# Writing out the twelve looped turns of TensorE's feed-forward program

**Profile.** How to read it: one execution, slowest core, us unless ns; L and a number is a source line. 1 busy time by engine, 2 the same in 40 slices (tenths; PEclk the granted TensorE clock), 3 DMA queues, 4 the chain that set the end, 5 groups by cost and what they waited for, 6 DMA issues and landing times.

```text
span 428.7 us, 23970 instructions
## 1 busy us (share of the span) xinstructions
PE 382.5 (89%) x10125; PEld 330.8 (77%) x10125; DVE 349.6 (82%) x763; ACT 287.5 (67%) x439; POOL 140.3 (33%) x158
## 2 busy tenths in 40 slices
PE   1787799799999999897898899999999999999775
PEld 1566688688888888685787788888888888888664
DVE  6987788789898998545989699999999999999811
ACT  3668677678887887527767567766677666776531
POOL 8457577878898886300000000000000000000000
PEclk9999999999999999759999999999999999999995
DMA  6964699745654200005564655676555775657640
GB/s 171 365 235 152 189 381 342 249 149 189 202 194 149 73 1 2 2 2 146 174 175 131 209 154 198 158 224 206 152 202 162 220 217 145 199 161 223 206 129 7
DMA packets 63761, 73.39 MB, mean 171 GB/s; under 512 B 41192, under 2 KB 52200, under 8 KB 63720
## 3 DMA queue, kind: packets, MB, share of 16 engines
q1 hardware_dynamic: 63720, 72.81, 54.7%
HBM read 62.52 MB, written 10.27 MB: 170 GB/s over the span
## 4 chain that ended last, share of the span: by engine, by line
PE 70%; ACT 12%; issue 6%; DVE 3%; ACTq 0%; DVEq 0%
PE ps L1425 7%; PE ps L1452 6%; PE ps L1441 6%; PE ps L1234 6%; PE ps L1495 5%; PE ps L1463 4%; ACT v_sb L714 4%; PE ps L1389 3%; PE ps L1398 3%; ACT pf L613 3%; PE ps L1512 3%; PE ps L1400 3%; PE ps L1399 3%; PE ps L1267 2%; PE ps L1281 2%
## 5 line engine op out<-in xcount | busy, mean ns | idle before, releaser
L560 POOL TENSOR_TENSOR y_all<-y_all,x_all x15 | 6.8, 457 | 213.0 <-ACT y_all L735 213.0
L493 POOL TENSOR_TENSOR nat<-ctxf_all,nat 128x640 f16<-128x640 f32 x32 | 54.6, 1708 | 24.0 <-ACT nat L602 23.9
L499 POOL TENSOR_TENSOR p<-pf,p 128x672 f16<-128x672 f32 x32 | 55.0, 1719 | 21.3 <-ACT p L616 21.1
L1234 PE MATMUL ps<-ident,nat 128*128 128x128 f16 x768 | 56.6, 223 | 5.0 <-DVE ctxT L879 2.8
L1234 PEld LDWEIGHTS ps<-ident,nat 128*128 128x128 f16 x768 | 45.1, 99 | 7.6 <-issue 6.1
L602 ACT CAST nat<-ctxf_all 128x1536 f16<-128x1536 f32 x32 | 47.5, 1483 | 4.0 <-DMA ctxf_all<-in_ctx_dram 2.6
L879 DVE COPY ctxT<-ps 128x1024 f16<-128x1024 f16 x64 | 42.4, 682 | 2.7 <-PE ps L1234 2.7
L1400 PE MATMUL ps<-xn,mT 128*128 128x112 f16 x256 | 39.8, 213 | 1.1 <-issue 1.1
L1398 PE MATMUL ps<-xn,mT 128*128 128x112 f16 x256 | 40.1, 214 | 0.0
L1399 PE MATMUL ps<-xn,mT 128*128 128x112 f16 x256 | 39.9, 213 | 0.0
L613 ACT ACTIVATE pf<-ps 128x672 f32<-128x672 f32 x32 | 23.7, 741 | 24.0 <-PE ps L1267 24.0
(11 more groups left out here) (175 smaller groups left out, 1164.5 us busy)
## 6 DMA issues: line engine op xcount, KB each, us to landing
ctxf_all<-in_ctx_dram SPq DMA_DIRECT2D x32, 704.0 KB
ctxf_all<-dv_dram SPq DMA_DIRECT2D x16, 952.0 KB, 4.9
ctxf_all<-dm_dram SPq DMA_DIRECT2D x16, 896.0 KB, 4.7
ctxf_all<-pj_dram SPq DMA_DIRECT2D x16, 256.0 KB, 4.7
pj_dram<-ctxf_all SPq DMA_DIRECT2D x16, 224.0 KB, 2.9
ctxf_all<-in_ctx_dram SPq DMA_DIRECT2D x32, 46.0 KB
dv_dram<-e_sb SPq DMA_DIRECT2D x2, 512.0 KB, 4.8
dm_dram<-e_sb SPq DMA_DIRECT2D x2, 512.0 KB, 5.6
```

What stands on the lines that cost most here:

```text
L493: pool.tensor_tensor(nat[k][:, 1, 7 * C:], ctxf[k][:, 7 * C:], nat[k][:, 0, 7 * C:], ALU.subtract).then_inc(natlo2, 1)
L499: pool.tensor_tensor(p16[:, 1, :, b, 0:S], pf[b][:, :, :], p16[:, 0, :, b, 0:S], ALU.subtract).then_inc(plo, 1)
L1234: last = pe.transpose(ps[:, (3 * b + c) % 2, :].bitcast(F16)[:, P * (j % 8):P * (j % 8) + P], nat[k][:, j // TK, C * (j % TK):C * (j % TK) ...
```

**Old kernel.**

| what | before |
|---|---|
| time, median of 3 runs | 433.28 us (433.08 to 435.15) |
| the profiled execution's own time | 430.87 us |
| its span in the trace | 428.7 us |
| PE busy in the span | 382.5 us (89%) |
| DVE, ACT, POOL busy | 349.6 us, 287.5 us, 140.3 us |
| chain that ended last, by engine | PE 70%, ACT 12%, issue 6%, DVE 3% |
| packets that load instructions, whole run | 30 (0.49 MB) and 11 (0.09 MB) |

**Computes.**

```python
def ffn(x, Wq, Wk, Wv, Ws, Wd, Wo):
    q = einsum('btc,hdc->bhtd', x, Wq)
    k = einsum('btc,hdc->bhtd', x, Wk)
    w, sel = top_k(einsum('btc,hec->bthe', x, Ws), 2)
    mix_v = einsum('bthk,bthke->bthe', sigmoid(w), one_hot(sel, E))
    v = einsum('bthe,bted->bhtd', mix_v, einsum('btc,edc->bted', x, Wv))
    probs = softmax(einsum('bhid,bhjd->bhij', q * scale, k), axis=-1)
    attn = einsum('bhij,bhjd->bihd', probs, v)
    _, sel_o = top_k(einsum('btc,hec->bthe', x, Wd), 2)
    mask_o = one_hot(sel_o, E).sum(axis=3)
    return einsum('bthe,bthd,efd->bthf', mask_o, attn, Wo).sum(axis=2)
x = x + cross_attention(layernorm(x), ctx)
x = x + ffn(layernorm(x))
```

**Patch.** The loop over turns 2 to 13 on PE becomes a loop of Python, so that each turn stands as its own instructions in PE's program, with constants where the register was. The loops of DVE and ACT stay.

```diff
             for i in range(0, 2):
                 iteration(i)
-            with pe.Fori(2, NP - 2) as i:
-                iteration(i)
-            for i in range(NP - 2, NP + 1):
+            for i in range(2, NP + 1):
                 iteration(i)
```

**Estimate beforehand.** The prediction took PE to bound the feed-forward part and to wait for unloaded code in written-out turns: 433.3 + 22 - 3 = 452.3 us. It predicted 452 us, between 440 and 462 us, with 0.90 for slower by over 0.5%.

**Effect.** Run time went up by 5.6%.

| what | before | written out |
|---|---|---|
| time, median of 4 runs each | 433.18 us (429.97 to 435.15) | 463.02 us (455.17 to 463.80) |
| ratio to the kernel before | | 1.056 (95% interval 1.0448 to 1.0673) |
| the profiled execution's own time | 430.87 us | 455.17 us |
| its span | 428.7 us | 453.3 us |
| PE busy | 382.5 us | 390.1 us |

The runs of the written-out kernel scatter, and the ratio is taken over those within 1.5% of the fastest alone (three of its six: 455.17, 455.88 and 460.29 us), so it is lower than the quotient of the two medians; it stands for 1.056 x 433.2 = 457 us.

What follows compares the result with a forecast made beforehand.

Steps and rivals of the forecast that it cites:

- PE sets the pace of the feed-forward part: Feed-forward loop: PE is busy 13.21 of 13.40 us a turn, so whatever holds PE up moves the end by as much.
- the jump of the loop is worth nothing: Seam between looped turns on PE: the chain shows no gap there, so removing the jump gains almost nothing.
- The prediction's sum: PE's turns 3 to 13 become like turns 1 and 2: 11 x 2.0 = 22 us, some 33 more packets.
- the 2 us taken off for a program that is loaded further ahead in a long straight run: PE's written-out turns: about 2 us less, in case a long straight run lets the loading get further ahead.
- The other term taken off, 1 us for the loop's entry and exit: Ends of PE's loop: about 1 us less, for the stalls at the loop's entry and exit.
- the full sum: Whole kernel: 433.3 + 22 us, before the 3 us were taken off.
- The rival of the prediction: Stalls come from several engines loading code at pipeline start; PE keeps 13.4 us a turn, 432.5 us; within 0.5% got 0.06.

**Why the prediction was right, and where it was off.**

The main cause of the measured outcome: PE runs out of program. Each written-out turn is code that PE has not loaded, and it loads it in packets of 1.05 MB / 64 = 16 KB, about three for a turn, later than PE needs them. With all turns written out, ten turns loaded 32 packets where ten looped turns loaded one, and they took 154.72 us in place of 133.80. When the loop was cut into six loops of two passes, the first passes took 14.2 to 21.2 us and the second passes 13.36 to 13.40 us in one and the same execution. That is the direct evidence: same instructions, same registers, loaded or not. It is not the missing jump either: with two turns in the body of the loop, the second turn of a body is entered without a jump, and in passes that loaded nothing it took 13.40 us.

- That PE sets the pace of the feed-forward part, so that its stalls move the end: right. A looped turn has PE busy for 13.21 of 13.40 us, and the 20.9 us added to ten turns make up most of the 453.3 - 428.7 = 24.6 us between the spans.
- That the jump of the loop is worth nothing: right as far as the traces show. Second passes of the loop are at 13.40 us with the jump in them, and none of the written-out turns 3 to 13 was shorter than 13.58 us.
- The prediction's sum was eleven turns at 2.0 us, 22 us, with about 33 more packets at 0.7 us. Measured: 34 more packets; ten of the turns cost 20.9 us and the eleventh, turn 13, took 14.37 us in place of 13.36, which makes 21.9 us; for each of the 31 packets more in the ten turns that is 20.9 / 31 = 0.67 us. The agreement is in part luck, because the 21.9 us hold about 3 us of a term that the sum left out, the clock: behind stalls of 2.25 and 2.03 us the granted clock was 0.53 and 0.50 for some 3 us each, and the gates and projections that fell into it took about 3 us more in all. The idle time alone grew by 14.5 us in ten turns, which is less than 2.0 us for a turn.
- The step that failed is the 2 us taken off for a program that is loaded further ahead in a long straight run. Nothing got further ahead: PE's idle time was 7.4 us in the turns 3 to 7 and 9.0 us in the turns 8 to 12, and the longest turns, 17.31 and 17.55 us, are turns 10 and 11.
- The other term taken off, 1 us for the loop's entry and exit, was too small at the entry and had the wrong sign at the exit. The turns 0 to 2 took 40.58 us in place of 43.08, 2.5 us less, and from the start of turn 14 to the end of the span it went from 36.5 to 38.4 us, 1.9 us more. Together that is 0.6 us off.
- So the time came out nearer to the full sum than to 452 us: the ratio of 1.056 stands for 457 us, and the median of 463 us lies 1 us above the range's end.
- About 3 of the 24.6 us of the span's growth are not the change's: PE reached turn 0 at 205.19 us in place of 201.94, in code that the change leaves alone. Over the six profiles of this study that start lies between 201.9 and 206.7 us, and in the written-out kernel with little data traffic it is 202.40 us.
- The rival of the prediction, that the stalls belong to the pipeline's start and that straight code by itself is loaded in time: wrong. In the turns 3 to 12 PE is the only computing engine with new code, as DVE and ACT are in their loops, and the stalls are there. That they came from the data's traffic was wrong too: with the DMA share cut from 0.55 to 0.07 the written-out kernel was still 1.052 times the looped one (452.90 against 430.57 us).

The Trainium skill, in "Runtime: NRT & Kernel Launch", section "Instruction fetch mechanics", has the program refilled in blocks of 16 KiB; the packets of this trace agree with that (1.05 MB in 64). It also says: "The cost of crossing a 16 KiB boundary is one DMA tail-bump, mostly hidden." In this kernel the measurement decides otherwise: 0.67 us for a block, the half-clock stretches included, on an engine whose stream has some 800 records of products and weight loads in 13.2 us. The same section prefers full unrolling, since a taken branch can leave the loaded window; here the branch of the one-turn loop went back to code that was there, and it was the unrolled form that stalled. With two turns in the body two jumps back did stall, for 5.78 and 5.56 us.

**What to carry to other kernels.**

A loop on the engine that sets the pace is worth keeping when one pass of it stays loaded: the passes after the first ran without a gap here, and writing them out cost 2.1 us for a turn of 13.4. The price can be read beforehand, by comparing the first pass of a loop with its later ones and by counting the packets of the instruction queue. Two turns to a body were no safe middle: that body was loaded again in some passes and came to 464.83 us, no better than all turns written out. No body between one turn and two was tried.

**What was not expected of the hardware.**

- From the landing of a packet of program to PE's next product behind a stall 1.23 to 1.58 us passed in the ten straight turns, and 1.27 to 1.59 us with little traffic. The transfers of the twelve packets that ended the stalls of the straight turns took 0.92 to 1.42 us, so the handing over costs about as much as the transfer or more.
- The longest stalls stand at a jump back to code that is gone, 5.78 and 5.56 us with the two-turn body, against at most 2.25 us in the ten straight turns. But a jump is not needed for a long one: with the loop cut into six, PE stood still for 5.16 us at 305.88 us, in the middle of the attended values of a first pass, and the packet that ended it (landing at 309.74 us) only started at 308.57 us, 2.7 us after PE had stopped. What decides when a packet starts is open.
- The loop body of one turn stayed loaded for all its passes (one packet in ten turns); a body of two turns (six packets' worth, by the 32 packets of ten turns) was free in three later passes and reloaded in two. What decides that is open too.
- Half-clock stretches follow some stalls of 2 us and not all: after the stall of 2.05 us at 273.73 us the next turn, 277.60 to 291.18 us, ran at 1.00, and the gates and projections right behind the stall took their usual 0.61 and 0.86 us.
